# Moving the copies of the transposed probabilities from ScalarE to VectorE, with more PSUM tiles in two projection stages

**Profiler page.** The page is one execution under the profiler, slowest core; times in us unless marked ns, Lnnn a source line. Parts: engine busy times, 40 slices in busy tenths (PEclk is TensorE's granted clock), DMA queues, the critical chain, the costliest instruction groups (busy, mean ns, idle before and its releaser), DMA issues.

```text
span 8475.6 us, 68884 instructions; the slowest of 8 cores (8315.2 to 8475.6 us)
## 1 busy us (share of the span) xinstructions
PE 5003.9 (59%) x23386; PEld 2344.7 (28%) x23736; DVE 2708.1 (32%) x6250; ACT 1730.9 (20%) x2321; POOL 279.4 (3%) x224
## 2 busy tenths in 40 slices
PE   3344440021356744455555555555589999999998
PEld 1111110011122212222222322333234444444444
DVE  3444450042135554444434343343210001110111
ACT  0111100011000013333434444434301110011100
POOL 0000000000000000000000000000001111011100
PEclk9677775555678865666666676666699988889999
DMA  4112119957930012222222122222233223443343
GB/s 91 61 46 59 55 41 114 113 133 147 114 66 26 30 41 55 59 67 56 61 64 63 53 75 54 68 62 62 82 112 81 70 65 95 114 109 75 77 117 110
DMA packets 622136, 644.88 MB, mean 76 GB/s; under 512 B 361632, under 2 KB 533792, under 8 KB 611104
## 3 DMA queue, kind: packets, MB, share of 16 engines
q0 software_dynamic: 51968, 246.95, 17.0%
q1 hardware_dynamic: 331744, 280.16, 11.3%
q10 hardware_dynamic: 238080, 113.33, 4.8%
HBM read 627.21 MB, written 190.84 MB: 97 GB/s over the span
## 4 chain that ended last, share of the span: by engine, by line
PE 46%; DVE 21%; ACT 10%; another core or an unknown queue 9%; issue 8%; ACTq 3%; DMA 3%; DVEq 0%; SPq 0%; POOL 0%; POOLq 0%
PE c_psd L1276 8%; DVE b_srow L1026 8%; PE c_psg L1258 8%; PE c_psu L1263 8%; PE b_pspv L1008 5%; ACT b_ptb L1087 5%; PE b_pspt L994 5%; ACTq L584 3%; ACT b_pb L1074 3%; PE b_pswo L1140 3%; PE a2b_psmm L777 2%; PE a2b_psmm L786 2%; DVE b_srow L1035 2%; PE a_psmm L451 1%
## 5 line engine op out<-in xcount | busy, mean ns | idle before, releaser
L994 PE MATMUL b_pspt<-i,b_pb 128*128 128x128 bf16 x4608 | 592.9, 296 | 1098.2 <-ACT b_ptb L1087 515.7
L1074 ACT ACTIVATE b_pb<-b_srow,b_bias 128x512 bf16<-128x512 f32 (+7 forms) x256 | 564.4, 2205 | 1146.9 <-DVE b_bias L1042 1146.1
L994 PEld LDWEIGHTS b_pspt<-i,b_pb 128*128 128x128 bf16 x4608 | 403.9, 128 | 1298.7 <-issue 1263.0
L1087 ACT ACTIVATE b_ptb<-b_pspt 128x512 bf16<-128x512 bf16 x1152 | 632.9, 593 | 627.3 <-PE b_pspt L994 620.7
L1026 DVE TENSOR_SCALAR_CACHE_REDUCE b_srow<-b_pss 128x512 f32<-128x512 f32 x1152 | 724.3, 687 | 52.1 <-PE b_pss L970 51.6
L1276 PE MATMUL c_psd<-c_hdn,c_dw 128*128 128x512 bf16 x2754 | 699.4, 419 | 9.6 <-DVE c_hdn L1299 4.7
L1258 PE MATMUL c_psg<-c_xn,c_gw 128*128 128x512 bf16 x2761 | 675.8, 398 | 32.9 <-DMA c_xn<-xnscr 29.4
L1263 PE MATMUL c_psu<-c_xn,c_uw 128*128 128x512 bf16 x2759 | 673.5, 397 | 3.6
L1062 DVE CAST b_ostg<-b_pspv 128x256 bf16<-128x256 f32 x128 | 54.3, 424 | 1561.2 <-PE b_pspv L1008 1561.2
L1008 PE MATMUL b_pspv<-b_ptb,b_vb 128*128 128x256 bf16 x2304 | 464.8, 389 | 123.0 <-ACT b_ptb L1087 123.0
L1299 DVE TENSOR_TENSOR c_hdn<-c_sg,c_su 128x512 bf16<-128x512 f32 x176 | 121.8, 692 | 1210.4 <-ACT c_su L1337 1210.4
(11 more groups left out here) (128 smaller groups left out, 4949.0 us busy)
## 6 DMA issues: line engine op xcount, KB each, us to landing
c_gw<-g POOLq DMA_DIRECT2D x88, 512.0 KB, 6.2
c_uw<-u POOLq DMA_DIRECT2D x88, 512.0 KB, 7.0
c_dw<-d POOLq DMA_DIRECT2D x32, 1408.0 KB, 14.1
a_xbuf<-xb SPq DMA_DIRECT2D x32, 1024.0 KB, 4.8
g<-gateT POOLq DMA_DIRECT2D x1, 22528.0 KB, 223.4
u<-upT POOLq DMA_DIRECT2D x1, 22528.0 KB, 428.5
d<-downT POOLq DMA_DIRECT2D x1, 22528.0 KB, 379.5
kscr<-a_kst ACTq DMA_DIRECT2D x128, 128.0 KB, 1.9
```

Of the source, the lines that this page charges most:

```text
L994: mm_ = e.transpose(ps_pt[bq % 2][:, u * 128:(u + 1) * 128], pb[combo][:, kc * 128:(kc + 1) * 128], i16[:])
L1074: kb.inc(e.activation(pb[combo][:, 0:nc_ * 512], srow[combo][:, 0:nc_ * 512], AF.Exp, bias=bias[combo][:], scale=1.0, accum_out=ell[combo] ...
L1087: kb.inc(e.activation(ptb[:, s_ * S + bq * 512:s_ * S + (bq + 1) * 512], ps_pt[bq % 2][:], AF.Copy), "a")
```

**Timings so far.**

- time, median of 3 runs: 8387.28 us (8354.61 to 8507.01)
- profiled execution, its own time: 8477.16 us
- span of its slowest core: 8475.6 us (cores 8315.2 to 8475.6)
- busy in the span: TensorE / VectorE / ScalarE: 5003.9 / 2708.1 / 1730.9 us
- busy 5000 to 5500 us (attention): TensorE / VectorE / ScalarE: 272.78 / 212.17 / 209.80 us, granted clock 0.70
- busy 6250 to 8475 us (FFN): TensorE / VectorE / ScalarE: 2108.36 / 280.86 / 267.82 us, granted clock 0.91

**Task.**

```python
xn = layernorm(x)                                   # x: 4 x 4096 x 2048
# latent attention, 16 heads
q_c    = rms_norm(xn @ wq_down.T);  kv_c = rms_norm(xn @ wkv_down.T)
q_nope, q_pe = q_c @ wq_up.T, rope(q_c @ wq_rope.T)      # 128 and 64 per head
k_nope, v    = kv_c @ wkv_up.T                           # 128 and 128 per head
k_pe   = rope(xn @ wk_rope.T)                            # shared by the heads
scores = (q @ k.T) / sqrt(192), causal
s      = (softmax(scores) @ v) @ wo.T
# gated FFN with ternary weights, inner size 5632
g      = silu(ffn(xn));  out = x + s * g
```

**Modification.** The copies from `ps_pt` to `ptb`, 1152 in all, go from ScalarE's list to VectorE's. They stand there behind the normalisation of their combo and ahead of the normalisation of the next one; the waits of TensorE point to VectorE's semaphore in their place. The rotating PSUM tiles `ps_mm` become three in a1 and four in a2b.

```diff
@@ a1 (allocation, TensorE, VectorE)
-            ps_mm = [ps(f"a1_psmm{i}", [128, 512], F32) for i in range(2)]
+            ps_mm = [ps(f"a1_psmm{i}", [128, 512], F32) for i in range(3)]
...
-                        slot = ps_mm[g % 2]
+                        slot = ps_mm[g % 3]
...
-                        kb.wgm(e, "v", f"a1_mmev_{g - 2}")
+                        kb.wgm(e, "v", f"a1_mmev_{g - 3}")
...
@@ a2b (allocation, TensorE, VectorE)
-            ps_mm = [ps(f"a2b_psmm{i}", [128, 512], F32) for i in range(2)]
+            ps_mm = [ps(f"a2b_psmm{i}", [128, 512], F32) for i in range(4)]
...
-                        slot = ps_mm[g % 2]
+                        slot = ps_mm[g % 4]
...
-                        kb.wgm(e, "v", f"a2b_mmev_{g - 2}")
+                        kb.wgm(e, "v", f"a2b_mmev_{g - 4}")
...
@@ b_tensor
-                                        kb.wgm(e, "a", f"b_ptev_{pg_}_{pc_}_{pn_ - 1}")
+                                        kb.wgm(e, "v", f"b_ptev_{pg_}_{pc_}_{pn_ - 1}")
                                     else:
-                                        kb.wgm(e, "a", f"b_ptev_{gih}_{combo}_{bq - 2}")
+                                        kb.wgm(e, "v", f"b_ptev_{gih}_{combo}_{bq - 2}")
...
@@ b_vec
                             kb.mark(f"b_pn_{gih}_{combo}", "v")
+                            for bq in range(nc_):
+                                kb.wgm(e, "p", f"b_tr_{gih}_{combo}_{bq}")
+                                if bq == 0 and s_ == 0:
+                                    kb.wgm(e, "p", (f"b_pv_{gih - 1}_1" if hh == 0
+                                                    else f"b_pv_{gih}_0"))
+                                kb.inc(e.tensor_copy(
+                                    ptb[:, s_ * S + bq * 512:s_ * S + (bq + 1) * 512],
+                                    ps_pt[bq % 2][:]), "v")
+                                kb.mark(f"b_ptev_{gih}_{combo}_{bq}", "v")
                             if s_ == 1:
                                 kb.wgm(e, "p", f"b_pv_{gih}_{hh}")
@@ b_scalar
-                        for combo in [0, 2, 1, 3]:
-                            s_ = combo // 2
-                            for bq in range(nc_):
-                                kb.wgm(e, "p", f"b_tr_{gih}_{combo}_{bq}")
-                                if bq == 0 and s_ == 0:
-                                    hh = combo % 2
-                                    kb.wgm(e, "p", (f"b_pv_{gih - 1}_1" if hh == 0
-                                                    else f"b_pv_{gih}_0"))
-                                kb.inc(e.activation(
-                                    ptb[:, s_ * S + bq * 512:s_ * S + (bq + 1) * 512],
-                                    ps_pt[bq % 2][:], AF.Copy), "a")
-                                kb.mark(f"b_ptev_{gih}_{combo}_{bq}", "a")
```

More of the change, by code:

```diff
@@ L1000, in b_tensor @@
                             if s_ == 1:
-                                kb.wgm(e, "a", f"b_ptev_{gih}_{2 + hh}_{nc_ - 1}")
-                                kb.wgm(e, "a", f"b_ptev_{gih}_{0 + hh}_{nc_ - 1}")
+                                kb.wgm(e, "v", f"b_ptev_{gih}_{2 + hh}_{nc_ - 1}")
+                                kb.wgm(e, "v", f"b_ptev_{gih}_{0 + hh}_{nc_ - 1}")
                                 kb.wgm(e, f"v0{hh}", f"b_v_{gih}_{hh}")
```

**Estimate beforehand.** In attention no engine was taken as the limit, but a chain passing from engine to engine. Savings of 184 us in attention and about 20 us in the query projection led to a forecast of 8200 us, range 8090 to 8330 us.

**After the run.** The edit saved 3.7% of the run time.

The changed kernel took 8160.29 us, the median of 10 runs (8056.22 to 8409.3), against 8485.54 us before, the median of 10 runs (8354.61 to 8840.76). The ratio is 0.9626, with a 95% interval of 0.9555 to 0.9697: 3.7% faster.

The account below looks back on a forecast made before the run.

Parts of the forecast that it names:

- 184 us in attention: Attention: net saving after adding hidden exponentials and faster copies, and subtracting normalisations, reciprocals, handoffs, first transposes and output copies.
- 20 in the query projection: Query projection: two more PSUM tiles let TensorE run ahead at the ends of chunks, about 20 us saved, an estimate.
- One remark of the prediction: Attention: transposes and copies of a step start only when ScalarE's fourth exponential is done; no size of its own.
- The faster copy: Attention copies: 594 ns on ScalarE become about 419 on VectorE; a block gains half of the 175 ns, 101 us.
- the prediction's slower case: Attention: VectorE becomes the serial link; copies at 690 ns and 1 us more handoffs per combo eat 423 us, about 8480 us.
- The step that was mis-sized: Attention: normalisations, hidden before, now stand between copies of two combos; costs 185 us, reciprocals 41 and handoffs 50.
- 64 us more for first transposes and output copies: Attention: about 1 us lost in each of 64 steps, the output copy now also standing ahead of a normalisation.
- The 423 us for three hidden exponentials: Attention: first combo's copies start after its own exponential; the other three hide behind transposes and copies, three quarters of 564 us.

**Why the prediction was right.**

**The time and the way.** The prediction was 8200 us, in a range of 8090 to 8330, faster; the kernel took 8160 us and is 3.7% faster, where 2.2% was forecast. It started from 8387 us, so it foresaw 187 us; the measured ratio makes about 314 us of the same time. (Its terms, 184 us in attention and 20 in the query projection, add up to 8183 us; the forecast was set a little above.) The main cause is the one forecast: ScalarE had all four exponentials of a step ahead of its first copy, and the change takes the copies out of that list. In a step at eight blocks, the first copy started 14.78 us after the first exponential began in the kernel before, and 6.30 us after it now. The attention stage fell from 2991 to 2752 us, and to 2746 us with the copies moved and the projections left alone. With the same VectorE copies put back behind the fourth exponential it took 2917 us, so 170 us of the gain are the earlier start, net of two normalisations a step that it puts between copies. One remark of the prediction was wrong, at no cost to the sum: it said that the transposes too wait for the fourth exponential. The first two blocks were transposed 8 us before their copy; only the copies, and the blocks behind them, waited. The Trainium skill, "PSUM — Partial Sum Buffer", section "Engine vs sequencer instructions", says that the queues of ScalarE and VectorE are strictly first in, first out. The trace agrees: before, transposed blocks ready at 5933.3 us were copied from 5941.45 us, behind exponentials that they didn't need.

**The faster copy.** The prediction counted half of the difference between a ScalarE copy and a VectorE copy, 0.087 us a block, because a block passes through transposes and copy in turn: 101 us. In a step at eight blocks copies now start 0.63 us apart and started 0.71 apart before, in stretches where the granted clock was 0.50 (1.2 GHz) in both kernels. Taken for all blocks that is, as an estimate, 0.08 x 1152 = 92 us. The Trainium skill, "VectorE: DVE Perf Modes", section "Why PSUM operands drop a tier", says that any operand in PSUM caps VectorE at twice its base rate, and an fp32 one at the base rate. The trace agrees: 424 ns for a bf16 copy of 128x512 out of PSUM, 691 ns for a copy of that shape from fp32 (in the query projection of the kernel before). Copies at 690 ns, on which the prediction's slower case stood, did not come. But the move to VectorE was not needed for most of the gain: with the copies left on ScalarE at 594 ns, and its list reordered to two exponentials, their copies, two exponentials, their copies, the stage took 2768 us, 224 of the 239 us.

**The step that was mis-sized: the normalisations.** The prediction said that they "were hidden behind later exponentials, and now each stands between the copies of two combos", and charged all four of a step, 185 + 41 + 50 = 276 us, and 64 us more for first transposes and output copies. Two things in this were wrong, in opposite directions. First, the normalisations were not all hidden: taking them out of the kernel before shortened attention by 142 us (mean of the cores). On VectorE's list the second head's first normalisation stood behind the first head's output copy already, and TensorE waited 2.21 us for it at eight blocks. Second, four of them on the path cost more than the 276 us charged: taking them out with the copies on VectorE shortened attention by 386 us (371 to 403). Only the difference, 244 us (229 to 260 core by core), is new. So the charge was 32 us too high, and that it came so near is luck: 110 us too little for the price, 142 us too much for what had been paid already. The 142 and the 386 us are not waits alone, since TensorE's clock changed too, but its transposes and products shrank by nearly the same in both (40 and 46 us), so the difference holds little of that.

In a step of the changed kernel, at two blocks as at eight, the first transposes put 0.84 us between the first normalisation and the first copy: 64 x 0.84 = 54 us. The sum with these terms is 423 + 92 - 244 - 54 = 217 us, where the stage gained 239 to 245. The prediction's 184 us missed by 55 to 61 us: 32 are the normalisations, 10 the first transposes, the faster copy goes 9 the other way, and 22 to 28 stay without a name. The 423 us for three hidden exponentials were not measured by themselves. Where neither kernel has a normalisation, moving the copies shortened attention by 495 us on core 2 (2849 to 2354), against 423 + 101 - 64 = 460 by the prediction's terms; part of that is the clock, 0.69 in the one stage and 0.74 in the other.

**The PSUM tiles.** The prediction gave the query projection (a2b) about 20 us. With the tiles alone it went from 957 to 937 us on average. It counted nothing for the projection of keys and values (a1), where the third tile made the stage end 14 to 20 us earlier.

**The whole.** Attention with 239 to 245 us and the projections with 35 to 40 make 274 to 285 us, 3.3 to 3.4% of the 8355 us that the shortest run of before took; the measured ratio's interval, 3.0% to 4.5%, holds it.

**What to carry to other kernels.**

Read the order of each engine's own list against what its instructions wait for: work that is ready but stands behind long instructions that it doesn't need is time to be had, and moving it up in the same list may give nearly all that moving it to another engine gives (224 of 239 us here). When work moves onto another engine's list, charge only what it newly exposes, and look in the trace before for what was exposed already. The normalisation is now the next place to look: without it attention was some 386 us shorter, though 46 us of that were transposes and products running faster.

**What the runs showed of the hardware.**

The same 32 products with the values took 3.65 us in one place and 6.21 in another of the changed kernel. The first of the two in TensorE's timeline, and the stretches around them (core 2: length, busy time of each engine with counts, granted clock, share and rate of the DMA):

```profile
5675.99 3.65 PE L1008 MATMUL b_pspv<-b_ptb,b_vb 128*128 128x256 bf16 x32 [0.78 <-DVE b_ptb L1064]
```
```profile
5675.90:5679.90 4.00, 3.91 (x34) 3.26 (x34) 0.08 (x1) 0.00 (x0) 0.00 (x0) 1.00 0.00 0
...
5720.00:5726.30 6.30, 6.21 (x32) 4.23 (x32) 0.00 (x0) 0.00 (x0) 0.00 (x0) 0.58 0.00 0
5707.40:5720.00 12.60, 8.09 (x64) 5.72 (x65) 8.14 (x18) 9.37 (x6) 0.00 (x0) 0.50 0.01 1
```

At the full clock (1.00, 2.4 GHz) they take 3.65 us; behind a stretch of transposes at 0.50 (1.2 GHz), in which TensorE was busy 8.09 of 12.60 us, they run at 0.58 on average and take 6.21. Of the sixteen such groups at eight blocks two took 3.65 us and the others 4.93 to 6.35.

In the kernel before without its normalisation, the eight transposes that follow the first head's product with no gap took 0.61 us at 1.00 in each of the eight steps at eight blocks (core 2). With the normalisation, behind a gap of 2.21 to 2.33 us, they took 1.01 us at 0.50 in five of the eight steps, 0.61 at 1.00 in two and 0.65 in one. So a gap of that length did not decide the clock by itself; one of the two:

```profile
5811.18 0.61 PE L994 MATMUL b_pspt<-i,b_pb 128*128 128x128 bf16 x8 [2.21 <-DVE b_linv L1051]
```

What raises the clock in one step and not in another these rows don't tell.
